# A decoder layer on eight cores: the output projection's chunks of the mixer multiplied as plain float32

**Profiler page.** One profiled execution on the slowest core, in us unless ns is written; L12 is line 12 of the kernel. 1 busy time (PEld: TensorE's weight loads), 2 busy tenths in 40 slices (PEclk: granted clock), 3 DMA queues, 4 the chain that ended last, 5 costly groups with the idle time before them and its releaser, 6 DMA issues.

```text
span 414.0 us, 4722 instructions; the slowest of 8 cores (404.3 to 414.0 us)
## 1 busy us (share of the span) xinstructions
PE 339.0 (82%) x1541; PEld 260.1 (63%) x1541; DVE 345.0 (83%) x485; ACT 226.9 (55%) x331; POOL 233.8 (56%) x122
## 2 busy tenths in 40 slices
PE   6979978699559496999595779959687896898986
PEld 5434556367548385668374647747476685897874
DVE  2580899998999989798999999899999997538651
ACT  4444995558637383669365365838257236353511
POOL 5000679475938673737486945676766677523231
PEclk8796989689968989599897878999889769899999
DMA  6967662626073726252526173507344256343000
GB/s 167 313 173 277 221 211 101 236 101 256 18 268 139 304 103 203 101 206 101 203 103 232 72 302 107 203 11 294 135 169 163 97 153 222 123 160 127 2 0 25
DMA packets 11816, 66.27 MB, mean 160 GB/s; under 512 B 1936, under 2 KB 2960, under 8 KB 5008
## 3 DMA queue, kind: packets, MB, share of 16 engines
q1 hardware_dynamic: 11792, 65.98, 46.0%
HBM read 65.58 MB, written 0.39 MB: 159 GB/s over the span
## 4 chain that ended last, share of the span: by engine, by line
PE 40%; DVE 25%; issue 15%; POOL 9%; ACT 5%; DMA 4%; SPq 1%; DVEq 0%; ACTq 0%; POOLq 0%
PE project L933 13%; DVE low L304 9%; POOL low L304 7%; DVE conv L744 4%; PE out_sum L933 4%; PE transposed L905 4%; PE project L939 4%; PE decay_logs L996 3%; DVE g L820 3%; PE mixed L1005 3%; PE decay_logs L995 3%; ACT high L468 2%; DMA ring<-w_in_dram 2%; PE out_sum L939 2%; DVE decay L757 2%
## 5 line engine op out<-in xcount | busy, mean ns | idle before, releaser
L304 POOL TENSOR_TENSOR low<-ring,high 128x1228 fp32r<-128x1228 f32 (+1 forms) x57 | 176.3, 3106 | 62.6 <-ACT high L468 27.9
L468 ACT ACTIVATE high<-ring 128x2048 fp32r<-128x2048 f32 (+1 forms) x52 | 96.2, 1855 | 1.1 <-DMA ring<-w_in_dram 0.6
L304 DVE TENSOR_TENSOR low<-ring,high 128x820 fp32r<-128x820 f32 (+1 forms) x57 | 91.7, 1631 | 4.3 <-PE project L939 3.9
L933 PE MATMUL project<-high,xh 128*128 128x512 f32 (+1 forms) x148 | 71.5, 483 | 16.7 <-DVE low L304 16.0
L422 POOL TENSOR_TENSOR xch<-hsT,dtT 128x512 f32<-128x512 f32 x16 | 22.7, 1418 | 93.4 <-ACT hsT L468 86.9
L933 PE MATMUL project<-low,xh 128*128 128x512 f32 (+1 forms) x148 | 67.3, 455 | 0.0
L541 ACT ACTIVATE ysum<-g 128x512 f32<-128x512 f32 x16 | 10.0, 627 | 81.9 <-DVE g L820 81.9
L744 DVE SCALAR_TENSOR_TENSOR conv<-transposed,cw,conv 128x127 f32<-128x127 f32 (+2 forms) x192 | 50.6, 338 | 1.2 <-ACT conv L511 1.2
L933 PEld LDWEIGHTS project<-high,xh 128*128 128x128 f32 x148 | 34.3, 232 | 25.6 <-issue 18.6
L757 DVE TENSOR_TENSOR decay<-decay,cbm 128x1024 f32<-128x1024 f32 x16 | 45.7, 2859 | 0.2
L939 PE MATMUL project<-high,xl 128*128 128x512 f32 (+1 forms) x148 | 42.9, 415 | 0.0
(11 more groups left out here) (153 smaller groups left out, 543.7 us busy)
## 6 DMA issues: line engine op xcount, KB each, us to landing
ring<-w_in_dram SPq DMA_DIRECT2D x36, 1024.0 KB, 5.4
ring<-w_out_dram SPq DMA_DIRECT2D x16, 1024.0 KB, 6.0
ring<-wq_dram SPq DMA_DIRECT2D x4, 768.0 KB, 4.3
ring<-wo_dram SPq DMA_DIRECT2D x4, 768.0 KB, 4.5
ring<-w_ffn_dram SPq DMA_DIRECT2D x1, 1024.0 KB, 4.8
ring<-wk_dram SPq DMA_DIRECT2D x1, 768.0 KB, 5.9
ring<-wv_dram SPq DMA_DIRECT2D x1, 768.0 KB, 4.3
ring<-lora_dram SPq DMA_DIRECT2D x1, 512.0 KB, 3.6
```

Source lines behind the costliest of these rows:

```text
L304: subtract(lo[:, cols], raw[:, cols], hi[:, cols].bitcast(F32), ALU.subtract).then_inc(s_low[who], 1)
L468: nc.scalar.activation(dst, src, ACT.Copy, **kw).then_inc(done, 1)
L933: ins = mm(dst, x, w, start=start and k == 0, stop=stop and not lows and k == len(terms) - 1)
```

**Old kernel.**

| | before |
|---|---|
| time, median of 3 runs | 415.4 us (414.35 to 417.43) |
| the profiled execution: span of its slowest core | 414.0 us |
| TensorE busy | 339.0 us, 82% |
| VectorE busy | 345.0 us, 83% |
| ScalarE busy | 226.9 us, 55% |
| GpSimd busy | 233.8 us, 56% |
| DMA queue 1 | 65.98 MB, 46.0% of 16 engines' span |
| chain that ended last, by engine | PE 40%, DVE 25%, issue 15%, POOL 9%, ACT 5%, DMA 4% |

**Task.**

```python
proj = jnp.einsum('bsd,ed->bse', x, in_proj_w)          # gate, hs, B, C, dt
...                                                     # causal convolution, silu, dt, decays
y = Y.reshape(b, s, INTER)                              # INTER = 128 heads * 64 = 8192
g = y * jax.nn.silu(gate)
gg = g.reshape(b, s, G, INTER // G)                     # G = 8 groups
var = jnp.mean(gg * gg, axis=-1, keepdims=True)
gg = gg * jax.lax.rsqrt(var + EPS)
out = gg.reshape(b, s, INTER) * norm_w
return jnp.einsum('bsi,oi->bso', out, out_proj_w)
```

**Patch.** The chunks of the output projection are no longer split: they are multiplied from the raw ring, with `gm` itself, as plain float32, as the first six chunks are. `gh`, `gl` and their semaphores are gone. The raw ring has 6 slots for 4, `high` 5 for 6, `low` 3 for 4; a raw slot with an `out` chunk is free when its product is done. One call, `take("wq", 3)` on ScalarE, moves two steps later.

```diff
--- before.py
+++ after.py
@@ -38,7 +38,7 @@
 LORA_SCALE = 2.0
 QUADS = NH // 4
 SLOT = KT * CH
-RING, HIGHS, LOWS = 4, 6, 4
+RING, HIGHS, LOWS = 6, 5, 3
 DECAYS = 5
 BURST = 4
 DT_OPS, LN_OPS, POOL_CONSTANTS = 17, 3, 16
@@ -86,7 +86,7 @@
 
 
 
-SPLIT = {"hs": "act", "out": "act", "gate": "act", "B": "act", "C": "act", "wk": "act", "wv": "act", "wq": "act", "wo": "vector", "ffn": "vector"}
+SPLIT = {"hs": "act", "gate": "act", "B": "act", "C": "act", "wk": "act", "wv": "act", "wq": "act", "wo": "vector", "ffn": "vector"}
 SPLITS = [c for c in CHUNKS if c[0] in SPLIT and c not in START + [("gate", 0), ("hs", 1), ("hs", 2)]]
 POOL_SHARE = 0.6
 
@@ -189,8 +189,6 @@
             ysum = sb1("ysum", [128, CH])
             g = sb1("g", [128, CH])
             gm = sb1("gm", [128, CPT, S])
-            gh = sb1("gh", [128, CPT, S], F32R)
-            gl = sb1("gl", [128, CPT, S], F32R)
             ss = sb1("ss", [128, NB])
             gv = sb1("gv", [128, NG])
             gr = sb1("gr", [128, NG])
@@ -243,7 +241,7 @@
         s_hsT, s_hsTe, s_xch, s_dhs = sem("hs_transposed"), sem("hs_rows"), sem("hs_dt"), sem("hs_d")
         s_diff, s_exp, s_m = sem("decay_logs_done"), sem("decays"), sem("decay_products")
         s_y, s_y1, s_g, s_ss = sem("y_product"), sem("y_added"), sem("gated"), sem("squares")
-        s_gT, s_gm, s_gh, s_gl = sem("g_transposed"), sem("g_weighted"), sem("g_high"), sem("g_low")
+        s_gT, s_gm = sem("g_transposed"), sem("g_weighted")
         s_gs, s_gv, s_gr, s_res = sem("group_squares"), sem("group_variance"), sem("group_root"), sem("residual_added")
         s_cinT, s_ch2, s_cl = sem("context_transposed"), sem("context_high"), sem("context_low")
         s_xp, s_xe = sem("qkv_product"), sem("qkv_rows")
@@ -623,10 +621,10 @@
             take("wq", 2)
             act.wait_ge(s_xp, 2)
             qkv_rows(PJ[1], v[:, 0])
-            take("wq", 3)
             x_ready(1)
             act.wait_ge(s_used, done("wk", 0))
             qkv_rows(PJ[0], kq[:, 1])
+            take("wq", 3)
 
             def queries(kv):
                 act.wait_ge(s_used, done("wq", kv))
@@ -760,18 +758,9 @@
 
                 dve.wait_ge(s_gT, t + 1)
                 if t:
-                    dve.wait_ge(s_gl, t)
+                    dve.wait_ge(s_used, done("out", t - 1))
                 tt(gm[:, :, :], tiles(T0[:, :]), nw[:, CPT * t:CPT * (t + 1)].unsqueeze(2).broadcast_to([128, CPT, S]),
                    ALU.mult).then_inc(s_gm, 1)
-
-            def g_parts(t):
-
-                dve.wait_ge(s_gm, t + 1)
-                if t:
-                    dve.wait_ge(s_used, done("out", t - 1))
-                nc.vector.tensor_copy(gh[:, :, :], gm[:, :, :]).then_inc(s_gh, 1)
-                dve.wait_ge(s_gh, t + 1)
-                tt(gl[:, :, :], gm[:, :, :], gh[:, :, :].bitcast(F32), ALU.subtract).then_inc(s_gl, 1)
 
             def group_variance(k):
                 dve.wait_ge(s_ss, BPG * (k + 1))
@@ -796,7 +785,6 @@
             for t in range(NB):
                 if t:
                     g_weighted(t - 1)
-                    g_parts(t - 1)
                 if t + 1 < NB and t != CB_AT:
                     decay_product(t + 1)
                 if t == NB - 2:
@@ -834,7 +822,6 @@
                 for kind, i in extra(t):
                     taps(kind, i)
             g_weighted(NB - 1)
-            g_parts(NB - 1)
             group_variance(NG - 1)
             take_l("wq", 0)
             take_l("wv", 0)
@@ -1015,11 +1002,11 @@
                 transposes(T0, pieces(g, CPT, 128), s_gT)
 
             def out_product(t):
-                pe.wait_ge(s_gh, t + 1)
+                pe.wait_ge(s_gm, t + 1)
                 if t % BPG == 0 and t:
                     pe.wait_ge(s_res, t // BPG)
-                product(OUT[:, :], None, gh, gl, ("out", t), D, s_used,
-                        start=t % BPG == 0, stop=t % BPG == BPG - 1, x_low=(s_gl, t + 1))
+                product(OUT[:, :], gm, None, None, ("out", t), D, s_used,
+                        start=t % BPG == 0, stop=t % BPG == BPG - 1)
 
             def warm(n):
 
```

**Outcome.** The kernel now needs 9.2% less time.

| | before | after |
|---|---|---|
| time, median of 4 runs each | 416.4 us | 378.6 us (375.5 to 379.9) |
| ratio of the times | | 0.908, 95% interval 0.902 to 0.915 |
| the profiled execution: span of its slowest core | 414.0 us | 376.6 us |
| 14 rounds on that core, from the first group's add to the last | 246.7 us, 17.6 each | 214.9 us, 15.35 each |

The change takes 37.8 us, 9.2%. In the profiled executions 31.8 us of it lie in the 14 rounds (246.7 - 214.9), and 5.0 us ahead of them (the first group's add comes at 94.7 us in place of 99.7). The part behind them is nearly unchanged, 66.9 us before and 66.3 us after.

What follows compares the result with a forecast made beforehand. VectorE was taken to bound the mixer's rounds, then TensorE; rounds falling from 17.6 to 16.0 us save 26 us over 16 rounds, with the final 65 us unchanged, giving 390 us, range 375 to 405.

Steps and rivals of the forecast that it cites:

- VectorE limits the rounds before, and its relief makes TensorE the limit: Mixer's sixteen rounds: VectorE, busy 33 to 35 of every 35 us, bounds them; needing 11.5 us afterwards, it yields to TensorE.
- The relief is what VectorE itself no longer does, 5.3 us a round, 3.4 of them for g: VectorE each round: loses 1.9 us of weight split, 1.1 us for gh and 2.3 us for gl, of about 16.8 busy.
- TensorE then needs 14.9 us a round: TensorE in the rounds: 14.2 us busy each, plus 0.65 us because the plain product takes 3.44 us against 2.8.
- The round comes to 16.0 us: Mixer round: from 17.6 to 16.0 us, 1.6 us less over 16 rounds, 26 us, with some TensorE waits staying.
- TensorE's clock rises as its gaps close: TensorE in the rounds: shorter gaps should raise its granted clock of 0.81 to 0.90, which falls to half after waits.
- The deeper raw ring keeps the transfers ahead: Ring of raw weight chunks: more slots should keep transfers ahead, at 0.35 to 0.58 of their time before the change.
- The end at 422 us by plain products at half clock: Strongest way to lose: low clock makes plain products take about twice 3.44 us, delaying the next gate's; 0.07 for slower.

**Why the prediction was right, and where it was not.**

The change makes the kernel faster by 37.8 us, of which the forecast saw 26 (390 us, range 375 to 405; measured 378.6). The main cause of the measured outcome is that the output chunks' split is gone, and in it GpSimd's subtraction: put back alone, as an operation that nobody reads, it took the kernel from 378.6 to 401.2 us; the whole split took it to 404.2 us, the two operations on g (the rounded copy of its weighted rows, and their difference from it) to 389.4 us. The prices of the last two, 25.5 and 10.7 us, come to 36.2 us, near the 37.8. Each was measured by itself and beside the plain product; whether they add up together was not tried.

- **VectorE limits the rounds before, and its relief makes TensorE the limit: right on the cores that set the time.** VectorE was busy 234.8 of 246.7 us in fourteen rounds (the forecast's "33 to 35 of every 35 us" passes over a stretch with 30.8) and is now at 167.8 of 214.9; TensorE is at 207.7. The chain that ended last has TensorE for 69% in place of 40%. On a core at full clock it is less clear: with half of the plain product left out its round fell by 0.3 us only, from 14.54 to 14.22, and TensorE waited for the convolution's taps instead.
- **The relief is what VectorE itself no longer does, 5.3 us a round, 3.4 of them for g: this step failed.** It took GpSimd's 3.2 us a round off the list and gave them no price.
```profile
203.28 1.23 DVE L757 TENSOR_TENSOR decay<-decay,cbm 128x1024 f32<-128x1024 f32 x1
```

```profile
246.36 3.27 POOL L304 TENSOR_TENSOR low<-ring,high 128x1228 fp32r<-128x1228 f32 x1
246.87 3.84 DVE L757 TENSOR_TENSOR decay<-decay,cbm 128x1024 f32<-128x1024 f32 x1
```

So the 5.3 us themselves were in good part waiting. The shortest of each kind before were 0.43 us for the copy, 0.69 us for the difference and 1.0 us for VectorE's part of a chunk's low parts, 2.1 us together. The work on g was accordingly worth less than its length: back in place it brought 45.5 us of subtractions and some 12 us of copies, but VectorE's busy time rose by 21.0 us, as the low parts behind it fell from 76.9 to 49.2 us, and the kernel by 10.7 us. The Trainium skill, SBUF — State Buffer, section SBUF: two separate sides, describes the pair of ports that the two engines share as an exclusive lock for a whole instruction, which an operation of VectorE with two SBUF inputs needs too. The trace agrees: g, with both inputs in SBUF, went from 0.69 to 2.58 us and ended 0.55 us after GpSimd's subtraction, and the sum before it, with one input in PSUM, stayed at 0.68 us beside it.

- **TensorE then needs 14.9 us a round: the number came out, partly by luck.** It was busy 14.8 (207.7 / 14) on the slowest core, but at a clock of 0.84, where the forecast expected the clock to rise from 0.87. On a core at 0.97 it was busy 13.3 (186.4 / 14). The plain product's 0.43 us steps held at full clock; where the clock is 0.81 a chunk takes 4.20 us in place of 3.44.
- **The round comes to 16.0 us: mis-sized.** It measured 15.35 us on the slowest core, 0.5 us over TensorE's busy time where 1.1 was allowed for, and 14.54 us on a core at full clock. Over 14 rounds the 0.65 us make 9 us of the 11 that the forecast fell short by. The waits of TensorE for low parts, 16.0 us between 60 and 300 us before, are not there any more on that core.
- **TensorE's clock rises as its gaps close: right on four cores, wrong on the ones that set the time.** In the rounds it went from 0.87 or 0.88 to 0.95 to 0.98 on cores 2 to 5, and to 0.84 to 0.86 on the others. Core 0 was at 0.81 from 155 to 225 us while TensorE was busy without a gap. Core 0 took 0.81 us a round more than core 5, 11 us over fourteen rounds; that the clock is all of it was not tried. (The 0.63 us that the forecast gives for an instruction at the lower clock stands in the trace just ahead of the line it points to, which has 0.58.)
- **The deeper raw ring keeps the transfers ahead: right, but told as a side matter.** It is a condition. With the old rings the changed kernel took 422.0 us, a ratio of 1.012 to before (1.002 to 1.023), with ScalarE waiting 46.3 us in the rounds for chunks on one of its cores in place of 1.2 us. A raw slot with an output chunk is now held until its product is done. By itself the new set of rings earns nothing: the kernel before with it took 424.3 us, a ratio of 1.019 (1.007 to 1.031), and GpSimd waited for free low slots, of which there were three for three split chunks a round.
- **The end at 422 us by plain products at half clock didn't come:** the product's 128 instructions took 698 ns in the median, between the 592 ns of full clock and the 1222 ns of the longest.

What stays open: how the 22.5 us of GpSimd's subtraction divide between VectorE's stretched operations (14.0 us in the product for g), GpSimd's own later work (16% of the chain) and TensorE's lower clock in that run (0.850 for 0.876); and the price of ScalarE's rounding and VectorE's part of the split alone, of which only the sum with GpSimd's is measured and whose remainder, 3.0 us, is within the runs' spread.

**What to carry to other kernels.**

- Before pricing work on GpSimd as free, look for VectorE's operations that take two or three times their shortest time (here 1.23 and 3.84 us for the same one), and see what GpSimd runs beside them. Where such an operation sits on the path to the next stage, taking work off the idle engine can be worth more than taking work off the busy one: here 22.5 us for one subtraction a round on GpSimd, 10.7 us for two operations a round on VectorE.
- A buffer that is read later than before needs more slots, although nothing else about the transfers changes: find what frees each slot, and how far behind the issue that now comes. Change the ring's depth and the reader together.
- Leaving out half of a product shows whether its engine is the limit, if the same core is compared at the same clock: here the round gained 0.3 us of the 1.7 that were left out. On a core whose clock had been at 0.81 it gained 1.2 us, of which 0.8 goes with the clock that came back.

**What the runs showed of the hardware.**

- **A granted clock of 0.81 under unbroken work.** TensorE's two levels are 1.2 and 2.4 GHz, but cores 0 and 1 of the changed kernel stood at 0.81 of full speed from 170 to 210 us with TensorE busy all the time (fp32r steps of 0.263 us), while cores 2 and 5 had 1.00 with 37 of 40 us busy. Cores 6 and 7, too, were at 0.81 from 170 us on. In the profiled execution before the change no core has such a plateau, and its clock falls to 0.50 around waits and returns to 1.00. With half of the output product left out, the profiled execution has none either (1.00 on all eight cores from 150 to 180 us), but in three further executions some cores' mean clock was 0.84 to 0.88, so the smaller product doesn't surely prevent it. The Trainium skill, TensorE: Matmul & The Clock Gate, section Seeing it yourself, tells of a current limiter that takes a die to 13/16 of the clock, 81.2%.
